# A cast of the expert's hidden layer moves from ScalarE to VectorE

## The diff under test

The copy to the high part is taken out of ScalarE's job, with its waits. VectorE's job does it instead, with `tensor_copy`, ahead of the subtraction of the same pair, after a wait for the pair's two Gelus. The subtraction still waits for the semaphore of the cast, which VectorE itself now raises.

```diff
@@ -1628,11 +1628,6 @@
                         act.wait_ge(k.e_lo, n * PAIRS + (f // 2 + 1))
                     nc.scalar.activation(hid[:, f, :], ps[:, f // 2, (f % 2) * JOB:(f % 2 + 1) * JOB], ACT.Gelu,
                                          bias=b1[q][:, f:f + 1]).then_inc(k.e_act, 1)
-                    if f % 2:
-                        if f == 1:
-                            act.wait_ge(k.e_down, n * TILES + TILES)
-                        act.wait_ge(k.e_act, n * FB + (FB + f + 1))
-                        nc.scalar.copy(hidp[0][:, f - 1:f + 1, :], hid[:, f - 1:f + 1, :]).then_inc(k.e_dhi, 1)
 
             jobs(act, first_row(act, "act_row"), entry(act, "pairs", 0, E0 // 2), job)
 
@@ -1648,6 +1643,8 @@
                 dve.wait_ge(k.e_down, n * TILES + TILES)
                 for g in range(PAIRS):
                     f = slice(2 * g, 2 * g + 2)
+                    dve.wait_ge(k.e_act, n * FB + (FB + 2 * g + 2))
+                    nc.vector.tensor_copy(hi[:, f, :], hid[:, f, :]).then_inc(k.e_dhi, 1)
                     dve.wait_ge(k.e_dhi, n * PAIRS + (g + 1))
                     nc.vector.tensor_tensor(lo[:, f, :], hid[:, f, :], hi[:, f, :], ALU.subtract).then_inc(k.e_lo, 1)
                 load_next()
```

## The program it belongs to

```python
topv, topi = jax.lax.top_k(logits, TOP_K)
w = jax.nn.softmax(topv, axis=-1)
hidden = jax.nn.gelu(jnp.einsum('bld,efd->blef', x, w1) + b1, approximate=False)
exp_out = jnp.einsum('blef,edf->bled', hidden, w2) + b2
sel = jnp.take_along_axis(exp_out, topi[..., None], axis=2)
fused = jnp.sum(w[..., None] * sel, axis=2)
```

## The kernel as it stood

| | before |
|---|---|
| median of 3 runs | 1594.94 us (1594.07 to 1598.47) |
| profiled execution: its own time | 1594.07 us |
| its span | 1591.9 us |
| TensorE busy | 1374.0 us, 86% |
| VectorE busy | 922.6 us, 58% |
| ScalarE busy | 706.2 us, 44% |
| GpSimd busy | 511.8 us, 32% |
| mean granted TensorE clock | 0.919 of full speed |

### One profiled run, no edit

The page is one execution under the profiler, slowest core; times in us unless marked ns, Lnnn a source line. Parts: engine busy times, 40 slices in busy tenths (PEclk is TensorE's granted clock), DMA queues, the critical chain, the costliest instruction groups (busy, mean ns, idle before and its releaser), DMA issues. The chain is left out here.

```text
span 1591.9 us, 24769 instructions
## 1 busy us (share of the span) xinstructions
PE 1374.0 (86%) x8658; PEld 1144.5 (72%) x8659; DVE 922.6 (58%) x1648; ACT 706.2 (44%) x1434; POOL 511.8 (32%) x483
## 2 busy tenths in 40 slices
PE   8848699895998789999999999798998996819992
PEld 3435366584994479999999999356887885519992
DVE  4864889838447843453353434767787774135652
ACT  3425877523123055545454655125565561215540
POOL 1330199633000333471080402422212100045663
PEclk9977799996998879999999999899999998759996
DMA  6000000001000032021020000000000000263423
GB/s 225 0 0 1 13 1 1 0 1 53 1 1 0 1 109 104 0 106 53 0 95 11 0 0 0 27 1 1 1 1 1 1 1 0 80 244 127 176 79 114
DMA packets 25242, 64.88 MB, mean 41 GB/s; under 512 B 4354, under 2 KB 16532, under 8 KB 20242
## 3 DMA queue, kind: packets, MB, share of 16 engines
q1 hardware_dynamic: 23634, 59.85, 10.5%
q0 software_dynamic: 1536, 4.10, 0.8%
HBM read 54.07 MB, written 9.44 MB: 40 GB/s over the span
## 5 line engine op out<-in xcount | busy, mean ns | idle before, releaser
L1652 DVE TENSOR_TENSOR ehidl<-hT,ehidh 128x512 fp32r<-128x512 f32 x148 | 136.6, 932 | 138.0 <-ACT ehidh L1635 137.4
L1629 ACT ACTIVATE hT<-ps,eb 128x256 f32<-128x256 f32 x296 | 124.4, 472 | 162.3 <-PE ps L1474 162.3
L1954 ACT ACTIVATE pr<-ps,nmax 128x256 f32<-128x256 f32 (+7 forms) x128 | 94.0, 739 | 103.0 <-DVE nmax L1984 102.8
L1474 PE MATMUL ps<-kh,qz 128*128 128x512 f32 (+3 forms) x384 | 125.0, 379 | 3.4 <-ACT pr L1954 1.9
L1659 DVE SCALAR_TENSOR_TENSOR X<-ps,wE,X 128x256 f32 x74 | 35.9, 485 | 108.1 <-PE ps L1474 98.5
L1635 ACT CAST ehidh<-hT 128x512 fp32r<-128x512 f32 x148 | 92.0, 621 | 4.7
L1984 DVE TENSOR_REDUCE nmax<-ps 128x1 f32<-128x256 f32 (+7 forms) x128 | 91.0, 749 | 1.0 <-PE ps L1894 0.6
L1553 POOL TENSOR_TENSOR eb<-eb1s,consts 128x8 f32<-128x8 f32 x8 | 2.1, 259 | 270.5 <-PE ps L1474 263.6
L1474 PE MATMUL ps<-hTh,ew_0h 128*128 x288 | 82.1, 285 | 6.8 <-issue 6.8
L1474 PEld LDWEIGHTS ps<-kh,qz 128*128 128x128 f32 x384 | 76.2, 199 | 13.4 <-ACT pr L1954 4.8
L1474 PE MATMUL ps<-ew_1h,ehidh 128*128 128x256 f32 x304 | 85.1, 280 | 0.5 <-POOL ew_1l L1573 0.5
(11 more groups left out here) (516 smaller groups left out, 4279.0 us busy)
## 6 DMA issues: line engine op xcount, KB each, us to landing
ew1s<-in_ew_dram SPq DMA_DIRECT2D x9, 1024.0 KB, 4.7
ew2s<-in_ew_dram SPq DMA_DIRECT2D x9, 1024.0 KB, 6.4
fw1s<-in_fw_dram SPq DMA_DIRECT2D x8, 1024.0 KB
fw2s<-in_fw_dram SPq DMA_DIRECT2D x8, 1024.0 KB
slot_rows<-zero SPq DMA_DIRECT2D x1, 2560.0 KB, 9.5
xr<-slot_rows SPq DMA_DIRECT2D x5, 512.0 KB, 5.9
xT<-in_xT_dram SPq DMA_DIRECT2D x4, 512.0 KB, 7.8
X<-in_x_dram SPq DMA_DIRECT2D x1, 2048.0 KB, 18.8
```

The costliest lines, as they stand in the source:

```text
L1474: last = nc.tensor.matmul(out, lhs[a], rhs[b], start=(start and n == 0), stop=(stop and n == 2), **kw)
L1629: nc.scalar.activation(hid[:, f, :], ps[:, f // 2, (f % 2) * JOB:(f % 2 + 1) * JOB], ACT.Gelu, bias=b1[q][:, f:f + 1]).then_inc(k.e_act, 1)
L1652: nc.vector.tensor_tensor(lo[:, f, :], hid[:, f, :], hi[:, f, :], ALU.subtract).then_inc(k.e_lo, 1)
L1954: nc.scalar.activation(pr[:, n % 3, u, 0:wide], half(n, u, wide), ACT.Exp, bias=nmax[:, n % 2, u:u + 1], accum_out=sums[:, u, n:n + 1]).th ...
```

## On the chip

Change in run time: +1.4%.

The changed kernel took 1619.07 us in the median (1617.02 to 1622.39, 4 runs) against 1596.7 us (1594.07 to 1600.3, 4 runs): a ratio of 1.0141, interval 1.011 to 1.0171, or 22.5 us (0.0141 times 1596.7). The profiled execution has a span of 1617.3 us and took 1619.42 us. (The network runs on two sequences of 1024 tokens, 2048 in all.)

A forecast was written before the change was run, and what follows sets the result against it. The prediction took TensorE to bound the first mixture's jobs. It added 9 us (six splits) and 1 us (GpSimd finishing later) to 1594.9, giving 1604.9; it predicted 1604 us, range 1595.5 to 1611.

The forecast's parts named there:

- TensorE bounds the mixture: First mixture's 37 jobs: TensorE always busy, 1.41 us a group of 12 matmuls; VectorE's pair, 1.12 to 1.3 us, fits under it.
- VectorE's cast takes turns with GpSimd as its subtraction does: Beside GpSimd's weight subtractions: a VectorE cast also waits, about 0.95 us for each of GpSimd's four tensor_tensors.
- A job beside a weight split loses 1.5 us: Mixture jobs beside six of eight weight splits: low parts reach TensorE late, about 1.5 us new stall each, 9 us together.
- GpSimd finishes later where two splits follow each other: Back-to-back weight splits: GpSimd, held by four more VectorE instructions per job, ends later, costing 1 us.
- The strongest way not to be slower: Jobs beside splits: holds total 3.8 us whatever VectorE runs, some 0.2 us a job left, 1596 us; within 0.3%: chance 0.27.

## Review

### Why the kernel became slower, and where the prediction fell short

The main cause of the 22.5 us is that VectorE and GpSimd take turns. A job is one expert on one block of 256 tokens. While GpSimd casts and subtracts the weights of a later expert (a weight split), each cast or subtraction of VectorE waits for the GpSimd instruction under way (it is held), and the change doubles the VectorE instructions that can be held, from four to eight a job. With GpSimd's split cut to slivers of 8 and 4 columns the same change moved the time from a ratio of 0.997 to 0.9965 against the kernel before, that is, not measurably; with the split it costs 1.41%. The Trainium skill states in "SBUF — State Buffer", section "Who interferes with whom", that VectorE and GpSimd share one pair of SBUF ports under an exclusive lock, that a VectorE copy or cast in a two-port mode and a GpSimd instruction block each other, and that a VectorE instruction with two SBUF inputs contends with a GpSimd instruction that reads SBUF. The traces agree: a cast was held up to 1.11 us and a subtraction 0.98 us behind a GpSimd subtraction. The section also says that a VectorE instruction with at most one SBUF input, outside those modes, does not contend. The traces agree here too: the addition of the output, which has one input in PSUM (L1656), stayed at 483 to 488 ns in all 74 cases.

Point by point:

- *TensorE bounds the mixture, ordinary jobs stay at 11.3 us, and taking the casts off ScalarE gains nothing.* Right. They took 11.31 us, or 11.09, after the change as before it, and the slack ahead of the output grew only from 3.06 to 3.24 us.
- *VectorE's cast takes turns with GpSimd as its subtraction does, read from one cast in the MLP that took 5.04 us instead of 0.69.* Right. Casts of 0.43 us took 1.50 to 1.54.
- *A job beside a weight split loses 1.5 us, six such jobs, 9 us.* The mechanism and the count of six were right, the size was off: they lost 2.45 us each, 14.8 us in all. The prediction let only GpSimd's four subtractions hold VectorE. VectorE, later than before, then ran into GpSimd's small multiply and casts of the second weight matrix, three more holds of 0.44, 0.40 and 0.29 us. Before the change its last subtraction ended at 667.52 us and those casts began at 667.53, so no row of that job showed such a hold. With the second matrix's split cut to slivers the loss was 1.68 us, so the casts behind were worth 0.77 (0.55 if the 11.09 us of most neighbouring jobs is taken for the ordinary job); the rest goes with holds of 0.98 to 1.11 us where 0.95 was put.
- *GpSimd finishes later where two splits follow each other, 1 us, and nothing is lost elsewhere.* This was the term most out of size: the other jobs cost about 8.5 us. The first job lost 1.4 us beside five of GpSimd's eight additions of biases, which the prediction did not look at (three of VectorE's subtractions there took 1.46 or 1.47 us, two casts 1.37 and 1.50). The second and third lost 2.9 us to the first split. It was not counted among the six, since before the change these two jobs still had slack: 3.01 and 1.74 us of wait ahead of the output, where a job without slack shows 1.40. The two jobs where splits follow at once lost 3.9 us, and the jobs behind three others 0.3. The step that failed was to sort the stretches by whether they had used up their slack *before*: with twice as many turns a stretch that had slack loses it too.
- *The strongest way not to be slower: the holds come to 3.8 us whatever VectorE runs, and only 0.2 us a job is left.* The held time was not capped so. It rose to 5.3 us a job (0.98, 1.11, 0.98, 1.07, 0.44, 0.40, 0.29), because GpSimd always had a next instruction. And a cap would not have saved the job: with the second matrix's split cut to slivers the holds came to 4.15 us (0.98, 1.11, 0.98, 1.08), and it still lost 1.68 us.
- *1604 us, 1595.5 to 1611.* Slower was right; the cost was forecast at about 10 us and measured at 22.5. In the pair of profiles the jobs lost 23.3 us by the change (14.8 and 8.5). Of these 1.8 us were hidden at the end of the mixture: the next phase waits for GpSimd's last split in both kernels, 7.67 us from the last job's first addition to the next phase's first matmul before and 5.89 after. The prediction had no term for this wait.

Halving the size of GpSimd's instructions halved each hold (cast 1.1 to 0.54 us, subtraction 0.98 to 0.42 us) and took the loss of the six jobs from 2.45 to 0.64 us: this ties the cost to the instruction that is waited out, not to the columns moved. It did not mend the kernel (ratio 1.0121, not clear of the 1.0141 by the intervals), as the split itself grew from 17.7 to 22.3 us: TensorE then waited 4.4 us for weights in one job, and 4.3 us more at the end of the mixture, 10.16 us where it was 5.89.

What stays open: the loss of each early job and of the two jobs between back-to-back splits was read from the traces and not isolated one by one. That the first job's loss comes from the bias additions rests on the holds, and on TensorE's wait of 1.3 us there, which stayed when the split was cut to slivers.

### What to carry to other kernels

Before an elementwise operation is moved to VectorE, look at what GpSimd runs at the same time, and price it by the number of VectorE instructions, each with one GpSimd instruction's hold, and not by its duration of 0.43 us. Step through the contended stretch until VectorE is done, since it will meet whatever GpSimd runs next, and do so for every stretch where the two meet, also those that still had slack. Look too at what the end of the phase waits for: here it was GpSimd's last split, which hid part of the loss in one kernel and cost 4.3 us more in another. ScalarE, where this cast took 619 to 626 ns in all 148 cases with GpSimd at work or not, was the right place though it is the slower engine for it.

### What the runs showed of the hardware that was not expected

- One VectorE cast was held for all of four GpSimd memsets of 128x2048 in a row: it began at 587.69 us, the memsets ran from 587.16 to 594.20, and it ended at 594.48. With two such memsets (589.04 to 592.59 us) a cast that began at 589.57 ended at 592.87. Behind subtractions and casts of GpSimd the holds were those of one instruction each. So turns are not granted behind every kind of instruction.
- A hold is shorter than the GpSimd instruction: a GpSimd subtraction of 128x512 took 1.29 us at the least, and held VectorE 0.98 us.
- TensorE has two rates at full granted clock. Without any wait a job of 96 matmuls takes 11.31 us in some stretches and 11.09 in others, in one and the same execution:

```profile
736.70:782.00 45.30, 45.30 (x387) 45.30 (x386) 15.01 (x25) 22.42 (x48) 0.00 (x0) 1.00 0.00 0
850.00:894.00 44.00, 44.00 (x383) 44.00 (x382) 14.97 (x24) 23.55 (x49) 0.00 (x0) 1.00 0.00 0
```

These are two stretches of the kernel before (length, busy us and instructions of TensorE, weight load, VectorE, ScalarE and GpSimd, granted clock, DMA): 117.8 ns a matmul (11.31 us over 96) against 115.5 (11.09 over 96), GpSimd and the DMA idle in both. The rate changed at a job beside a split or a new expert, in kernels with and without the change. What sets it was not found. Of the 37 jobs 13 ran at 11.09 us in the profile of the kernel before, 6 in that of the changed kernel, and from none to 22 in those of the experiments, so that between two profiles it can be worth up to 5 us of the mixture (22 times 0.22). It should not be taken for an effect of a change.
